# Routing of a two-layer mixture of experts: wide logit products, merged counts, marks numbered by ScalarE

## The diff under test

In the second layer the logits are formed transposed: the router weights are loaded and 512 tokens stream past (as the first layer's gate does), ScalarE copies the 8 x 512 result to the new tile `lT`, and four small transposes per batch bring it back to tokens by experts. In both layers the eight triangle products of a count become one of 64 columns. The numbered marks are made by ScalarE, as eight copies of 128 x 72 with a scale per partition, and no longer by one GpSimd multiplication of 128 x 576.

```diff
+        lT = sb("lT", [E, 2, SEQ])
...
-            @block.gpsimd
-            def _(pool):
-                for c in range(CHUNKS):
-                    g = c % ROUNDS
-                    pool.wait_ge(s["tile_found"], c + 1)
-                    if c >= 2:
-                        pool.wait_ge(s["numbered"], c - 1)
-                    nc.gpsimd.tensor_tensor(
-                        numbered_mark[:, c % 2, :, :], tile_mark[:, c % 2, :, :],
-                        const["token"][:, g * G:(g + 1) * G].unsqueeze(2).broadcast_to([P, G, COLS]),
-                        ALU.mult).then_inc(s["tile_marked"], 1)
...
-                        act.wait_ge(s["gate_in_psum" if first_layer else "logits_in_psum"], q - 1)
+                        act.wait_ge(s["gate_in_psum"], q - 1)
...
-                def gelu(q):
+                def leave_gate(q):
                     act.wait_ge(s["gate_in_psum"], q + 1)
                     if q >= 2:
                         act.wait_ge(s["logits_in_psum"], q - 1)
-                    nc.scalar.activation(gT[0:GATE_HID, q % 2, :], ps_g[0:GATE_HID, :], ACT.Gelu,
-                                         bias=w["gate_bias"][:, 0:1]).then_inc(s["gate_done"], 1)
+                    if first_layer:
+                        nc.scalar.activation(gT[0:GATE_HID, q % 2, :], ps_g[0:GATE_HID, :], ACT.Gelu,
+                                             bias=w["gate_bias"][:, 0:1]).then_inc(s["gate_done"], 1)
+                    else:
+                        nc.scalar.copy(lT[:, q % 2, :], ps_g[0:E, :]).then_inc(s["gate_done"], 1)
...
+                for c in range(CHUNKS):
+                    g = c % ROUNDS
+                    act.wait_ge(s["tile_found"], c + 1)
+                    if c >= 2:
+                        act.wait_ge(s["numbered"], c - 1)
+                    for i in range(G):
+                        at = g * G + i
+                        ins = nc.scalar.activation(numbered_mark[:, c % 2, i, :], tile_mark[:, c % 2, i, :], ACT.Copy,
+                                                   scale=const["token"][:, at:at + 1])
+                    ins.then_inc(s["tile_marked"], 1)
...
-                    nc.tensor.matmul(ps_g[0:GATE_HID, :], w["gate_a"][:, :], xTa[:, q % 2, :], start=True, stop=False)
-                    nc.tensor.matmul(ps_g[0:GATE_HID, :], w["gate_b"][:, :], xTb[:, q % 2, :], start=False,
+                    rows = GATE_HID if first_layer else E
+                    wa, wb = (w["gate_a"], w["gate_b"]) if first_layer else (w["router_a"], w["router_b"])
+                    nc.tensor.matmul(ps_g[0:rows, :], wa[:, :], xTa[:, q % 2, :], start=True, stop=False)
+                    nc.tensor.matmul(ps_g[0:rows, :], wb[:, :], xTb[:, q % 2, :], start=False,
                                      stop=True).then_inc(s["gate_in_psum"], 1)
...
-                            nc.tensor.matmul(lg, xTa[:, q % 2, tok], w["router_a"][:, :], start=True, stop=False)
-                            ins = nc.tensor.matmul(lg, xTb[:, q % 2, tok], w["router_b"][:, :], start=False, stop=True)
+                            ins = nc.tensor.transpose(lg, lT[:, q % 2, tok], const["ident"][0:E, 0:E])
...
                 def count(r):
                     pe.wait_ge(s["marked"], r + 1)
+                    own = slice(r * G, (r + 1) * G)
+                    nc.tensor.matmul(ps_c[:, own.start * E:own.stop * E], before[:, :],
+                                     both[:, own, :].rearrange("p t e -> p (t e)"), start=False, stop=False)
                     for t in range(r * G, (r + 1) * G):
-                        nc.tensor.matmul(ps_c[:, t * E:(t + 1) * E], before[:, :], both[:, t, :], start=False, stop=False)
...
-                    if first_layer and 0 <= n - 1 < BATCH:
+                    if 0 <= n - 1 < BATCH:
                         gate(n - 1)
-                    if 0 <= n - 1 - first_layer < BATCH:
-                        score(n - 1 - first_layer)
+                    if 0 <= n - 2 < BATCH:
+                        score(n - 2)
```

More of the change, by code:

```diff
@@ L1471, in _ @@
                         keep(q)
-                    if q >= 1 and first_layer:
-                        gelu(q - 1)
+                    if q >= 1:
+                        leave_gate(q - 1)
                 act.wait_ge(s["shifted"], 1)
                 nc.scalar.activation(e[:, :, :], e[:, :, :], ACT.Exp).then_inc(s["exp_done"], 1)
+                for c in range(CHUNKS):
[8 more added lines that the diff above has]
+                    ins.then_inc(s["tile_marked"], 1)
             @block.sync
@@ L1509, in score @@
                         pe.wait_ge(s["logits_taken"], r - 1)
[L1510 to L1516, removed]
+                    if first_layer and q == 0:
+                        pe.wait_ge(s["ones_in"], 1)
+                    pe.wait_ge(s["gate_done"], q + 1)
                     for t in range(T):
```

## The program it belongs to

```python
# layer 0
logits = _gelu(x @ w1 + b1) @ w2 + b2          # 192 -> 96 -> 8
routing = jax.nn.softmax(logits, axis=-1)
topv, topi = jax.lax.top_k(routing, 2)
...
# layer 1
logits = flat @ router_w.T                     # 192 -> 8
probs = jax.nn.softmax(logits.astype(jnp.float32), axis=-1)
top_w, top_i = jax.lax.top_k(probs, K)
top_w = (top_w / top_w.sum(-1, keepdims=True)).astype(x.dtype)
for e in range(E):
    w_e = jnp.sum(top_w * (top_i == e), axis=-1)[:, None]
    h = jax.nn.gelu(flat @ w1[e] + b1[e], approximate=False)
    out = out + w_e * (h @ w2[e] + b2[e])
```

## The kernel as it stood

| | |
|---|---|
| time, median of 3 | 2159.05 us (2156.03 to 2159.94) |
| the profiled execution | 2163.37 us, span 2161.6 us |
| granted TensorE clock, mean | 0.93 of full |
| TensorE busy | 1860.0 us (86%) |
| VectorE, ScalarE, GpSimd busy | 1324.0, 763.2, 1050.4 us |
| routing, first layer | 564.4 us to 637.3 us of the span |
| routing, second layer | 1664.3 us to about 1754.3 us |

### Its profile

The page is one execution under the profiler, slowest core; times in us unless marked ns, Lnnn a source line. Parts: engine busy times, 40 slices in busy tenths (PEclk is TensorE's granted clock), DMA queues, the critical chain, the costliest instruction groups (busy, mean ns, idle before and its releaser), DMA issues. The chain is left out here.

```text
span 2161.6 us, 32172 instructions
## 1 busy us (share of the span) xinstructions
PE 1860.0 (86%) x10326; PEld 1309.8 (61%) x10326; DVE 1324.0 (61%) x3145; ACT 763.2 (35%) x1478; POOL 1050.4 (49%) x820
## 2 busy tenths in 40 slices
PE   0378898889868991999999999999996969999997
PEld 0266776666556780555555555555554857777776
DVE  3455655554267662688888888898773354444443
ACT  0034444445304330444444444454542112222222
POOL 6433333332043435667677776766552044444443
PEclk9889999999959995999999999999997569999999
DMA  3122222221402221000000000100002302222221
GB/s 104 29 45 60 60 60 60 48 53 49 147 14 78 86 81 53 21 10 23 23 16 27 12 29 10 33 13 8 9 8 97 146 17 38 38 38 38 38 38 25
DMA packets 80772, 96.29 MB, mean 45 GB/s; under 512 B 21117, under 2 KB 65570, under 8 KB 79587
## 3 DMA queue, kind: packets, MB, share of 16 engines
q1 hardware_dynamic: 58196, 63.35, 10.3%
q0 software_dynamic: 21648, 30.69, 7.0%
q10 hardware_dynamic: 768, 0.20, 0.0%
HBM read 48.05 MB, written 26.87 MB: 35 GB/s over the span
## 5 line engine op out<-in xcount | busy, mean ns | idle before, releaser
L306 DVE CUSTOM_DVE_ANT_0 a_junk<-a_scores,attn0.causal_wide 128x128 f32<-128x128 f32 (+3 forms) x384 | 181.3, 488 | 182.6 <-PE a_scores L641 181.6
L1006 POOL TENSOR_TENSOR c_sums<-c_sums,c_probs 128x1024 f32<-128x1024 f32 x96 | 229.6, 2392 | 120.5 <-ACT c_probs L1083 118.2
L1083 ACT ACTIVATE c_probs<-c_turned 128x1024 f32<-128x1024 f32 x192 | 196.9, 1026 | 226.1 <-PE c_turned L1242 226.0
L814 DVE TENSOR_REDUCE c_nmax<-c_scores 128x2 f32<-128x1024 f32 x192 | 230.7, 1202 | 63.5 <-PE c_scores L1228 61.8
L476 ACT ACTIVATE a_probs<-a_turned 128x512 f32<-128x512 f32 (+3 forms) x384 | 162.7, 441 | 209.3 <-PE a_turned L655 203.5
L1633 POOL DMA_INDIRECT out<-ffn_y,ffn_order x71 | 112.6, 1586 | 195.7 <-ACT ffn_y L1740 189.7
L1624 POOL DMA_INDIRECT ffn_x<-ffn_src,ffn_order x142 | 137.9, 971 | 120.4 <-DVE ffn_weight L1690 84.5
L840 DVE RECIPROCAL c_den<-c_den 128x128 f32<-128x128 f32 x192 | 179.4, 938 | 13.0 <-ACT c_den L1121 12.8
L1266 PE MATMUL c_y_ps<-c_probs,c_v 128*64 128x512 f32 x768 | 183.5, 598 | 0.2 <-ACT c_y L1123 0.2
L1669 DVE COPY ffn_mxTa<-ffn_mxT_ps 128x128 f32<-128x128 f32 x142 | 41.2, 290 | 212.3 <-PE ffn_mxT_ps L1761 212.3
L641 PE MATMUL a_scores<-a_k_stack,a_q_stack 97*128 97x128 f32 (+3 forms) x384 | 149.7, 396 | 13.7 <-DVE a_nmax L306 6.9
(11 more groups left out here) (293 smaller groups left out, 4424.2 us busy)
## 6 DMA issues: line engine op xcount, KB each, us to landing
ffn_y<-ffn_y SPq DMA_DIRECT2D x71, 96.0 KB
a_k_stack<-a_hi SPq DMA_DIRECT2D x48, 128.0 KB, 3.0
a_q_stack<-a_hi SPq DMA_DIRECT2D x96, 64.0 KB, 2.6
ffn_src<-hid SPq DMA_DIRECT2D x16, 384.0 KB, 3.1
ffn1.up<-in_L_up SPq DMA_DIRECT2D x1, 4608.0 KB, 28.4
a_k_stack<-a_lo SPq DMA_DIRECT2D x24, 128.0 KB, 3.1
a_q_stack<-a_lo SPq DMA_DIRECT2D x48, 64.0 KB, 2.2
ffn_acc<-hid SPq DMA_DIRECT2D x8, 384.0 KB, 2.6
```

Of the source, the lines that this page charges most:

```text
L306: nc.vector.tensor_tensor_reduce(junk[:, m % 2, 0:(q + 1) * P], rows_ps[:, m % 2, 0:(q + 1) * P], w["causal_wide"][:, (T - 1 - q) * P:T * ...
L814: nc.vector.tensor_reduce(nmax[:, u % 2, t:t + T + 1:T], rows_ps[:, :, :], AX, ALU.max).then_inc(s["max_done"], 1)
L1006: nc.gpsimd.tensor_tensor(total, before, probs[:, u % 2, j, :, :], ALU.add).then_inc(s["summed"], 1)
L1083: nc.scalar.activation(probs[:, u % 2, j, :, :], cols_ps[:, :, :], ACT.Exp, scale=D1 ** -0.5).then_inc(s["exp_done"], 1)
```

## Expected

Routing was taken to run serially once per layer with nothing overlapping, so what it loses the end loses. Savings of 22 + 2 + 3 = 27 us gave 2132 us, range 2123 to 2142.

## Timing with the edit

Change in run time: -1.1%.

The change takes 2134.72 us in the median (2132.8 to 2138.9, 4 runs) against 2159.49 us for the kernel before: ratio 0.989, 95% interval 0.987 to 0.991, 24.8 us less. The forecast was 2132 us with a range of 2123 to 2142.

What follows compares the result with a forecast made beforehand.

Steps and rivals of the forecast that it cites:

- Second layer: Second layer's routing up to the counts: wide products give the first layer's shape, 60.5 to 38.5 us, 22 us saved.
- a later rise of the clock: Second layer's stage up to the counts: 2 us added to some 36.5 us, giving 38.5.
- that the wide products keep the clock up: Second layer's logits: wide 512-column products keep the clock up as in the first layer, at 3.80 us per batch.
- The feared way: Second layer: clock not lifted, wide products twice as long; copies add 6 us to marks; about 2164 us; slower 0.02.
- copies of 0.42 us: Chunk loop's marks, in the slower case: ScalarE's scaled copies at 0.42 us each add 6 us.
- First layer: First layer's routing: its counts save 2 us.
- The marks: Chunk loop: eight ScalarE copies take 1.6 to 2.8 us; -0.5 to +0.1 us per chunk, sixteen gain perhaps 3 us.
- The sum: Whole kernel: second layer 22, first layer 2 and marks 3 make 27 us saved.

## Afterwards

### Why the prediction was right in the sum, and where a step missed

The main cause, outright: in the second layer the stage up to the counts was granted TensorE's low clock, 1.2 GHz, from end to end, because of its narrow logit products (128 columns loaded to stream eight; eight such products in a batch, recorded as sixteen passes). Without them it is granted 0.96 of full in the middle, and the stage takes 37.0 us in place of 60.5: 23.5 of the 30.8 us that the routing lost. With the wide logits alone, counts and marks as before, the kernel fell by 21.4 us (2139.74 against 2161.14) and that stage to 39.4 us; with everything of the change but the logits, the stage stayed at a clock of 0.50 and at 56.4 us.

- **Second layer, 22 us forecast, 23.5 measured.** The forecast carried the first layer's stage over, took off what the second layer lacks, and added 2 us for a later rise of the clock, for 38.5 us; it took 37.0. The clock rose 4.9 us into the stage, 1.4 us later than in the first layer of before (3.5 us), where 2 us had been allowed. Reading the second layer against the first, which does more work in less time, found the clock that a busy share of 99% hides.
- **The step that failed: that the wide products keep the clock up.** The forecast named the narrow products as the difference and the wide ones as what holds the clock. With the wide pair added to the kernel before and the narrow products left in place, the clock rose in four of eight wide products and fell again within about 2 us of narrow ones; the mean was 0.58, the stage grew from 60.5 to 81.5 us and the kernel took 2181.08 us. So wide products alone do not keep it up; what counts is that the sixteen narrow passes of a batch went. Not every narrow product has to go: the first layer keeps eight such passes, 1.06 us of its batch of 3.80, at a granted clock of 1.00, and with the wide logits alone the old counts inside the batches, eight loads for streams of eight columns in each, ran at 1.00 as well. No run shows how many a batch bears between eight and sixteen, or whether it is their loads or their short streams that hold the clock down. The change adds the wide and removes the narrow at once, so the sum did not show the error.
- **The feared way.** The forecast named wide products at the low clock, twice as long, as the strongest way to lose. Its price was nearly right: with the wide pair added to the kernel before, two passes took 1.87 us where the full clock takes 1.02, and from that run a batch of the change at the low clock is estimated at 6.2 us, longer than the 5.79 of before. In the change its condition did not occur: the clock rose in the first wide product and stayed up for the rest of the batches. The copies of 0.42 us that it added did not come either; they took 0.252 us each.
- **First layer, 2 us forecast, 2.3 measured** (43.2 to 40.9): seven loads fewer in each count. In the second layer the merged counts are worth 2.4 us at the higher clock (39.4 against 37.0) and 4.1 us at the low one (60.5 against 56.4).
- **The marks, 3 us forecast, 5.0 measured**, 2.5 in each layer: the term that was sized too small. Over the sixteen chunks of both layers that is 0.31 us a chunk, inside the span that the forecast gave for one chunk but above the 0.2 that its sum used. The forecast had VectorE's mark right; it put eight scaled copies at 1.6 to 2.8 us, 2.2 in the middle, and they take ScalarE 2.02 (sixteen take 4.04). That is about GpSimd's 2.06, so ScalarE is no faster at it. The gain is VectorE's mark, 0.76 us each time in place of 1.29: two chunks take 4.96 us in place of 5.51, about that 0.53 less. Before, a mark that started at 1739.51 us beside GpSimd's multiplication ended at 1740.80, 0.62 us after the multiplication did (1738.12 + 2.06 = 1740.18). The longest mark, 1.70 us, began at 1730.82, early in the multiplication of 1729.85, and it too ended 0.61 us behind it, at 1732.52: a mark that began during a multiplication did not end before it.
- **The sum.** 27 us forecast; the routing shows 30.8, the medians 24.8 and, timed a second time, 26.9. Every term came out above its forecast, and the medians fell short of the routing, so that they lie within 2 us of 27 is in part chance. Runs of one and the same kernel differ by 5 to 10 us from each other, the longer ones at a lower mean clock (before, 2157.2 us at 0.933 and 2164.1 at 0.929), and the time outside the routing was 1995.4 to 2000.7 us in six profiled executions; why the clock differs between runs is not explained.

The Trainium skill, page TensorE: Matmul & The Clock Gate, Part 1, says that a monitor sets the clock by how busy the engine has lately been, the throttled state being the default. This case agrees only in part: 0.50 was granted while the profile called TensorE busy for 60.47 of 61 us, so here the measurement decides: a stretch without gaps was held at the low clock. It agrees where the chunk loop, with gaps in TensorE's work, is granted 0.50 in the kernel after as well:

```profile
1702.00:1726.00 24.00, 15.39 (x64) 14.26 (x64) 18.36 (x27) 16.14 (x64) 0.00 (x0) 0.50 0.01 1
```

The Trainium skill, GPSIMD Engine Reference, Specifications, says that GpSimd shares its SBUF interfaces with VectorE and contends with VectorE instructions of two SBUF inputs. The mark of the tiles is one, and the trace agrees: 1.29 us beside GpSimd's work, 0.76 without. The mark of the places is one too, but it begins ahead of GpSimd's multiplication and is not held up (1.21 us, and 1.22 without GpSimd).

### What to carry to other kernels

Read the granted clock of each stretch beside its busy share: a stretch that is 99% busy at 0.50 can hide a large gain (here the same two wide passes took 1.87 us at 0.50 and 1.02 at 1.00). The way that worked here was to turn products that load much and stream little into ones that load little and stream much. Adding the second kind without removing the first made the kernel slower: sixteen narrow passes a batch took the clock down again, while eight, in the first layer, did not. When an element-wise step moves off GpSimd, look for the gain at VectorE, and not at the engine that takes it over. Cut two traces at the same instructions: stages repeat within 0.3 us where whole runs differ by 6.

### What the hardware showed that was not expected

- The clock went up and down within a batch: in the run with both kinds of product the same pair of narrow passes took 0.39 us and, 2 us later, 0.59; the same two wide passes took 1.02 and 1.87. Four of that run's eight wide pairs saw no rise at all.
- A wide pass costs the same with few weights: 592 ns at the full clock at the least, with 8 columns loaded and with 96, by these rows of the instructions on the gate's tile, kernel after:

```profile
L1506 PE MATMUL ffn_gate<-ffn_xTa,ffn0.gate_a x16: 592/592/641, 564.2 to 592.0; 128*96 128x512 f32 x16
...
L1506 PE MATMUL ffn_gate<-ffn_xTa,ffn1.router_a x16: 592/596/1023, 1665.5 to 1690.1; 128*8 128x512 f32 x16
```

- A copy of 72 columns with a scale per partition is recorded with 339 ns, but sixteen in a row take 4.04 us, 252 ns each: they overlap.
- VectorE's place mark, twice as wide, took 1.21 us beside GpSimd's work and 1.22 without it, while the tile mark was held up by 0.53 us. These are rows of the chunk loop, kernel before; the place mark had begun 0.16 us ahead of GpSimd, the tile mark began while GpSimd was at work:

```profile
1737.96 1.21 DVE L1417 TENSOR_TENSOR ffn_rank_mark<-iota,ffn_slotf 128x1024 fp32r<-128x1024 f32 x1
```
